# A fused adaLN, gated-delta attention and mixture-of-experts kernel: the gates computed in two halves, GpSimd's base products held back, constants moved later, idle products taken out, first tile loads addressed from registers

## The diff under test

- **Gates in halves.** Logits, exponentials, decays, their sums, rows and the token scalars are computed for 16 tiles at a time. The first half's gates stand on VectorE between the third and the fourth piece of `h_of`; the second half's decays, sums and rows stand inside the loop that makes M, after chunks 0 to 3.
- **GpSimd's base products wait** for `s_n1`, the normalising operations of the next piece.
- **Late constants.** `w_out_ga` is made ahead of the first join copies, and `region_bf`, `rev8`, the bounding of the second gate rows and `gb_diff` behind the last of VectorE's, ahead of the scan. The cleared right side of the elimination is written by GpSimd.
- **Idle products** are left out in the front and in the last four turns of the scan's loop; those ahead of the joins, and those after the routing totals, stay.
- **Tile loads.** SyncE reads the first four tile addresses before it waits for the last scatters; TensorE does the first tile's up product before it transposes the second tile.

```diff
+            def first_row(k):
+                return sp.value_load(sched_i[0:1, bass.ds(k, 1)], min_val=0, max_val=E * REGION)
+            def load_from(r, u):
+                sp.dma_start(tile_rows[u], bucket[bass.ds(r, P), :]).then_inc(s_load[u], 16)
+            def load(k, u):
+                load_from(first_row(k), u)
             sp.wait_ge(s_blank, 32)
             sp.wait_ge(s_rows, 1)
-            for r in range(RING):
-                n_sc = len(range(r, NCH, RING)) * B
-                sp.wait_ge(s_sc[r], 16 * n_sc)
-            def load(k, u):
-                r = sp.value_load(sched_i[0:1, bass.ds(k, 1)], min_val=0, max_val=E * REGION)
-                sp.dma_start(tile_rows[u], bucket[bass.ds(r, P), :]).then_inc(s_load[u], 16)
-            for u in range(UNROLL):
+            firsts = [first_row(u) for u in range(4)]
+            for n in range(NCH - RING, NCH):
+                sp.wait_ge(s_sc[n % RING], 16 * B * (n // RING + 1))
+            for u in range(4):
+                load_from(firsts[u], u)
+            for u in range(4, UNROLL):
                 load(u, u)
...
                 pool.wait_ge(s_h, g + 1)
+                pool.wait_ge(s_n1, min(g // 2 + 2, 4))
...
-            pool.wait_ge(s_tok, 1)
             pool.wait_ge(s_rk, NG)
             pool.wait_ge(s_base1, NG)
             for n in range(NCH):
+                pool.wait_ge(s_tok, 1 + n // (NCH // 2))
...
+            pool.wait_ge(s_mod, 2)
+            pool.memset(x_blk, 0.0).then_inc(s_xclear, 1)
+            pool.wait_ge(s_xclear, 1)
+            pool.memset(work[:, 1024:2048][:, 0:1024:Q + 1], 1.0).then_inc(s_xclear, 1)
+            pool.wait_ge(s_xclear, 2)
...
+            def gate_exps(h):
+                hs = half_tiles(h)
+                act.wait_ge(s_gz, h + 1)
+                act.activation(tok[:, 9:11, hs], tok[:, 9:11, hs], ACT.Exp, scale=-1.0)
+                link(act.activation(g_t0[:, hs], g_t0[:, hs], ACT.Exp, scale=-1.0))
+                act.activation(g_t0[:, hs], g_t0[:, hs], ACT.Ln, bias=one_t[:]).then_inc(s_ge, 1)
+            def decay_exps(h):
+                hs = half_tiles(h)
+                act.wait_ge(s_dec, h + 1)
+                act.activation(e_dec[:, hs], dec[:, hs], ACT.Exp)
+                act.activation(gam[:, hs], dec_sum[:, hs], ACT.Exp)
+                act.activation(d_dec[:, hs], g_t1[:, hs], ACT.Exp).then_inc(s_dece, 1)
+            def dec_t_copy(h):
+                act.wait_ge(s_dtp, h + 1)
+                act.activation(dec_t[h][:], dec_rows(h), ACT.Copy).then_inc(s_dt, 1)
             for i in range(4):
+                if i == 3:
+                    act.wait_ge(s_w, 16 * N_SMALL)
+                    act.activation(neg_a[:], alog[:], ACT.Exp).then_inc(s_nega, 1)
+                    gate_exps(0)
                 squares(i)
                 if i >= 2:
                     rkT_copy(i - 1)
...
-            act.wait_ge(s_w, 16 * N_SMALL)
-            act.activation(neg_a[:], alog[:], ACT.Exp).then_inc(s_nega, 1)
-            act.wait_ge(s_const, N_CONST)
-            act.wait_ge(s_gz, 1)
...
-            act.wait_ge(s_dtp, 1)
-            act.activation(dec_t[:], bank[4][0:3 * Q, 0:P], ACT.Copy).then_inc(s_dt, 1)
+            decay_exps(0)
+            dec_t_copy(0)
+            gate_exps(1)
...
+                if n == 2:
+                    decay_exps(1)
+                if n == 4:
+                    dec_t_copy(1)
...
+                    if g == groups[0]:
+                        normed.append(done(ins))
+                    else:
+                        ins.then_inc(s_n1, 1)
                 for j in range(2):
-                    after(normed[j])
+                    if j == 0:
+                        after(normed[j])
+                    else:
+                        dve.wait_ge(s_n1, i + 1)
...
-            bounded(2).then_inc(s_ga, 1)
+            bounded(2, work[:, 2048:3072]).then_inc(s_ga, 1)
             ln1_stats(2)
             h_of(1)
-            ln1_stats(3)
-            h_of(2)
-            h_of(3)
             dve.wait_ge(s_mod, 2)
             for b in range(B):
                 hi = bank[5 + 2 * b]
...
                 dve.tensor_scalar(mods[:, 4, b, :], hi[:, P:2 * P], 1.0, None, ALU.add)
                 ins = dve.tensor_copy(mods[:, 5, b, :], hi[:, 2 * P:3 * P])
             rows_there = done(ins)
-            dve.wait_ge(s_ga, 1)
             after(rows_there)
-            link(bounded(5))
-            dve.tensor_tensor(gb_diff[:], mods[:, 5, 1, :], mods[:, 5, 0, :], ALU.subtract)
+            dve.memset(dec3[:], 0.0).then_inc(s_hi, 1)
+            def gate_logits(h):
+                hs = half_tiles(h)
+                dve.wait_ge(s_logit, (h + 1) * NG // 2)
+                link(dve.tensor_tensor(z3[:, :, hs], logit_bank(h)[:, 0:3 * NT // 2].rearrange("p (t k) -> p k t", k=3),
+                                       nrm[:, hs].unsqueeze(1).to_broadcast([P, 3, NT // 2]), ALU.mult))
+                link(dve.tensor_scalar(z_alpha[:, hs], z_alpha[:, hs], dtb[:], None, ALU.add))
+                dve.scalar_tensor_tensor(g_t0[:, hs], z_alpha[:, hs], -1.0, z_alpha[:, hs], ALU.mult,
+                                         ALU.max).then_inc(s_gz, 1)
+                link(dve.tensor_scalar(g_t1[:, hs], z_alpha[:, hs], 0.0, None, ALU.max))
+            def decays(h):
+                hs = half_tiles(h)
+                dve.wait_ge(s_ge, h + 1)
+                link(dve.tensor_tensor(g_t1[:, hs], g_t1[:, hs], g_t0[:, hs], ALU.add))
+                dve.tensor_scalar(decay[:, hs], g_t1[:, hs], neg_a[:], None, ALU.mult).then_inc(s_decay, 1)
+                link(dve.tensor_scalar(tok[:, 9:11, hs], tok[:, 9:11, hs], 1.0, None, ALU.add))
+                link(dve.reciprocal(tok[:, 0:2, hs], tok[:, 9:11, hs]))
+                dve.tensor_tensor(beta_n[:, hs], beta[:, hs], nrm[:, hs], ALU.mult)
+            def sums(h):
+                hs = half_tiles(h)
+                dve.wait_ge(s_decp, h + 1)
+                dve.tensor_copy(dec[:, hs], decay_sums(h, 0))
+                dve.tensor_scalar(neg_dec[:, hs], decay_sums(h, 0), -1.0, None, ALU.mult)
+                link(dve.tensor_copy(dec_sum[:, hs], decay_sums(h, 1)))
+                dve.tensor_tensor(g_t1[:, hs], dec_sum[:, hs], dec[:, hs], ALU.subtract).then_inc(s_dec, 1)
+            def split(h):
+                hs = half_tiles(h)
+                link(dve.tensor_copy(dec3[:, 0, hs], dec[:, hs]))
+                link(dve.tensor_tensor(dec_res[:, 0, hs], dec[:, hs], dec3[:, 0, hs], ALU.subtract))
+                link(dve.tensor_copy(dec3[:, 1, hs], dec_res[:, 0, hs]))
+                link(dve.tensor_tensor(dec_res[:, 1, hs], dec_res[:, 0, hs], dec3[:, 1, hs], ALU.subtract))
+                dve.tensor_copy(dec3[:, 2, hs], dec_res[:, 1, hs]).then_inc(s_dec3, 1)
+            def token_scalars(h):
+                hs = half_tiles(h)
+                dve.wait_ge(s_dece, h + 1)
+                dve.tensor_tensor(beta_e[:, hs], beta[:, hs], e_dec[:, hs], ALU.mult).then_inc(s_tok, 1)
+            ln1_stats(3)
+            h_of(2)
+            dve.wait_ge(s_nega, 1)
+            dve.tensor_scalar(neg_a[:], neg_a[:], -1.0, None, ALU.mult).then_inc(s_nega, 1)
+            dve.wait_ge(s_nega, 2)
+            gate_logits(0)
+            h_of(3)
+            decays(0)
             dve.wait_ge(s_w, 16 * N_SMALL)
             dve.wait_ge(s_const, N_CONST)
-            dve.tensor_tensor(w_out_ga[:], w_out_sb[:].unsqueeze(1).to_broadcast([P, B, D]), mods[:, 2, :, :],
-                              ALU.mult)
-            dve.tensor_scalar(region_bf[:], iota8[:], float(REGION), float(P), ALU.mult, ALU.add)
-            dve.tensor_scalar(rev8[:], iota8[:], -1.0, float(E), ALU.mult, ALU.add).then_inc(s_mods, 1)
-            dve.wait_ge(s_mod, 2)
-            link(dve.memset(x_blk, 0.0))
-            dve.memset(work[:, 1024:2048][:, 0:1024:Q + 1], 1.0)
+            sums(0)
...
-            dve.wait_ge(s_nega, 1)
-            dve.tensor_scalar(neg_a[:], neg_a[:], -1.0, None, ALU.mult).then_inc(s_nega, 1)
-            dve.wait_ge(s_nega, 2)
-            dve.wait_ge(s_logit, NG)
-            link(dve.tensor_tensor(z3, bank[2][:, 0:3 * NT].rearrange("p (t k) -> p k t", k=3),
-                                   nrm[:].unsqueeze(1).to_broadcast([P, 3, NT]), ALU.mult))
...
+            gate_logits(1)
+            token_scalars(0)
...
+                if n == 0:
+                    decays(1)
+                if n == 1:
+                    sums(1)
+                if n == 2:
+                    split(1)
+                if n == 3:
+                    token_scalars(1)
...
             dve.memset(S[:, 0, :, :], 0.0).then_inc(s_S, 1)
+            dve.wait_ge(s_ga, 1)
+            dve.tensor_tensor(w_out_ga[:], w_out_sb[:].unsqueeze(1).to_broadcast([P, B, D]), mods[:, 2, :, :],
+                              ALU.mult).then_inc(s_mods, 1)
             def join64_copy(k):
...
                 join64_copy(k)
```

(94 more changed lines are left out.)

22 lines of the change are left out of this document (removed).

## The computation

```
mod = silu(c) @ wmod                      # six rows per batch: sa, ca, ga, sb, cb, gb; ga and gb bounded away from 0
h   = layernorm(x) * (1 + ca) + sa
x   = x + ga * (h + (gate * delta_rule(h)) @ W_out.T)
h   = layernorm(x) * (1 + cb) + sb
x   = x + gb * ffn(h)

delta_rule(h), per batch, in chunks of tokens:
  v = h @ W_write.T ; rk = h / |h| ; wk = rk shifted by one token
  gate, beta = sigmoid(h @ W_gate.T), sigmoid(h @ W_beta.T)
  decay = -exp(A_log) * softplus(h @ W_alpha.T + dt_bias)
  dec = cumsum(decay) in the chunk ; L = exp(dec_i - dec_j), lower triangle
  M = strict_lower((beta wk) @ wk.T * L) ; A = inv(I + M)
  v, wkcd = A @ (beta v), A @ (beta wk exp(dec))
  scan over chunks: v_new = v - wkcd @ S ; o = (rk exp(dec)) @ S + (rk @ wk.T * L) @ v_new
                    S = S exp(dec_last) + (wk exp(dec_last - dec)).T @ v_new

ffn(h): e = argmax(h @ centroids.T), alpha = sigmoid(the top affinity)
  y = h + relu(ln_e(h) @ w1[e].T + b1[e]) @ w2[e].T + b2[e] ; result alpha * y + (1 - alpha) * h
```

## The kernel as it stood

| what | before |
|---|---|
| time, median of 3 runs | 327.45 us (326.55 to 327.74) |
| the profiled execution | 327.68 us, span 325.5 us |
| busy, share of the span | PE 79%, DVE 76%, ACT 64%, POOL 48% |
| first bounding of the gate rows on VectorE, four operations | 17.82 to 19.15 us |
| second one, with GpSimd's products running | 46.90 to 51.39 us |
| granted clock, 20 to 30, 30 to 40, 40 to 50, 50 to 62 us | 0.50, 0.67, 0.56, 0.74 |
| granted clock, 62 to 84, 84 to 110, 150 to 230, 230 to 247 us | 0.91, 1.00, 0.89, 1.00 |
| loop that makes M | 62.11 to 83.8 us |
| the two products of a chunk with its keys, L1430, four instructions | 0.86 us at 63.14, 0.71 us at 72.31 |
| GpSimd's base products, 128x512 float32 | 1423 ns (L524) and 1276 ns (L526), eight of each |

### Profiler output for the unedited kernel

How to read it: one execution, slowest core, us unless ns; L and a number is a source line. 1 busy time by engine, 2 the same in 40 slices (tenths; PEclk the granted TensorE clock), 3 DMA queues, 4 the chain that set the end, 5 groups by cost and what they waited for, 6 DMA issues and landing times.

```text
span 325.5 us, 8062 instructions
## 1 busy us (share of the span) xinstructions
PE 257.5 (79%) x2167; PEld 216.4 (66%) x2168; DVE 248.1 (76%) x979; ACT 209.4 (64%) x729; POOL 156.1 (48%) x234
## 2 busy tenths in 40 slices
PE   0868297599666768999999988476899999999960
PEld 0325276477555557899989888341499999989950
DVE  3899997468899962379999999966178777777860
ACT  2086674399799942558897686563477777677720
POOL 6065562487486010033476766787034444444450
PEclk9965659599999967999999999857899999999995
DMA  7720000000000250000012722143323233333200
GB/s 199 193 83 1 0 2 0 0 3 1 0 0 4 62 198 2 2 0 3 19 52 70 275 81 69 41 141 111 85 76 99 83 95 90 99 85 90 81 30 0
DMA packets 20211, 20.57 MB, mean 63 GB/s; under 512 B 7616, under 2 KB 18116, under 8 KB 19920
## 3 DMA queue, kind: packets, MB, share of 16 engines
q1 hardware_dynamic: 17392, 13.78, 15.3%
q0 software_dynamic: 2784, 6.37, 5.5%
HBM read 12.56 MB, written 8.01 MB: 63 GB/s over the span
## 4 chain that ended last, share of the span: by engine, by line
PE 43%; DVE 27%; ACT 14%; issue 7%; DMA 3%; POOL 1%; SPq 1%; ACTq 1%; DVEq 0%
PE bank L1648 11%; PE bank L1658 10%; DVE h_all L886 5%; PE bank L1430 2%; ACT kd_all L710 2%; ACT wkbe_all L708 2%; ACT vb_all L717 2%; DMA x_all<-x 2%; PE bank L1526 2%; PE bank L1365 2%; PE bank L1533 2%; DVE ring L1085 2%; DVE h_all L894 1%; DVE h_all L891 1%; DVE st L871 1%
## 5 line engine op out<-in xcount | busy, mean ns | idle before, releaser
L606 POOL DMA_INDIRECT out<-h_all,vb_all x39 | 38.2, 978 | 52.7 <-DVE h_all L1304 51.2
L1658 PE MATMUL bank<-m_all,h_all 128*128 x312 | 42.3, 278 | 2.6 <-ACT h_all L837 1.2
L1648 PE MATMUL bank<-vb_all,rk_all 128*128 128x128 f32 x312 | 43.3, 282 | 0.0
L1283 DVE TENSOR_SCALAR h_all<-bank,b_sb 128x128 f32<-128x128 f32 x78 | 23.9, 347 | 24.5 <-PE bank L1648 18.0
L1658 PEld LDWEIGHTS bank<-m_all,h_all 128*128 128x128 f32 x312 | 37.9, 191 | 4.7 <-issue 4.6
L1648 PEld LDWEIGHTS bank<-vb_all,rk_all 128*128 128x128 f32 x312 | 37.8, 191 | 0.1
L589 POOL DMA_INDIRECT bucket<-work,slot_i x32 | 32.0, 1001 | 8.0 <-issue 7.7
L1365 PE MATMUL bank<-ones_bf,ident_bf 128*128 128x512 bf16 x93 | 32.0, 493 | 4.6 <-DVE h_all L894 2.3
L580 POOL TENSOR_TENSOR ring<-ring,mods 128x256 f32<-128x256 f32 x16 | 11.6, 726 | 43.7 <-DVE ring L1085 43.7
L830 ACT ACTIVATE vb_all<-bank,ln_b_sb,ln_g_sb 128x128 f32<-128x128 f32 x39 | 17.9, 459 | 20.5 <-PE bank L1640 18.1
L826 ACT ACTIVATE rk_all<-rkT_all 128x512 f32 x39 | 24.5, 633 | 6.7 <-issue 6.3
(11 more groups left out here) (253 smaller groups left out, 821.2 us busy)
## 6 DMA issues: line engine op xcount, KB each, us to landing
vb_all<-bucket SPq DMA_DIRECT2D x39, 130.0 KB, 2.1
x_all<-x SPq DMA_DIRECT2D x8, 256.0 KB, 5.4
rkT_all<-w_t SPq DMA_DIRECT2D x1, 2048.0 KB, 7.6
m_all<-w_t SPq DMA_DIRECT2D x1, 2048.0 KB, 8.5
bucket<-blank SPq DMA_DIRECT2D x1, 1040.0 KB, 5.7
out<-h_all,vb_all POOLq DMA_INDIRECT x39, 2.3
bucket<-work,slot_i POOLq DMA_INDIRECT x32, 2.8
h_all<-b SPq DMA_DIRECT2D x1, 512.0 KB, 4.3
```

Source lines behind the costliest of these rows:

```text
L606: pool.indirect_dma_start(out=out_rows, out_offset=bass.IndirectOffsetOnAxis(ap=tile_rows[u][:, COL_ID:COL_ID + 1].bitcast(U32), axis=0), ...
L1283: ins = dve.tensor_scalar(hidT[u % 2][:, c * P:(c + 1) * P], bank[2 + u % 2][:, c * P:(c + 1) * P], b1_sb[:, c:][:, bass.ds(e // P, 1)], 0 ...
L1648: ins = pe.matmul(bank[2 + 2 * half + u % 2][:, at * P:(at + 1) * P], w1_tile[:, u % 4, c * P:(c + 1) * P], zT[u % 2], start=True, stop=True)
L1658: ins = pe.matmul(bank[6 + u % 2][:, 0:D], hidT[u % 2][:, c * P:(c + 1) * P], w2_rows[:, c * D:][:, bass.ds(e, D)], start=(c == 0), stop=( ...
```

## Forecast, written ahead of the run

VectorE was taken to bound the front, then ScalarE after the change. Terms of -2 (front), +1 (late constants), -1 (drain) and -1.8 us (first load) gave -3.8 us, so 323.6 us, range 319.5 to 327.0 us.

## On the chip

The edit cost 1.9% of the run time.

The changed kernel takes 333.12 us (median of four, 331.13 to 335.55) against 327.06 us for the kernel before: a ratio of 1.0187 with a 95% interval of 1.0113 to 1.0261. It is about 6 us slower, where 3.8 us less was forecast. The profiled execution took 332.46 us with a span of 330.5 us, against 325.5 us. The mean granted clock fell from 0.89 to 0.855.

The account below looks back on a forecast made before the run.

Parts of the forecast that it names:

- The point on VectorE's stretched operations: Front: holding back GpSimd's products returns about 8 us of VectorE's time, most not reaching the end as ScalarE becomes the limit.
- The step on the loop's start: Last logits to the loop that makes M: 5 us of decays, sums and rows saved, 2 us of gain left.
- The slow clock: Front without idle products: low clock, last logits nearer 4 us than 2.17 us, and a slow start of the loop.
- The step that the second half's small operations hide in VectorE's idle time: Loop that makes M: the second half's small operations fit VectorE's idle time, leaving the front's 2 us gain whole.
- The late constants: Ahead of the scan's first new value: constants made later cost about 1 us, the bounding alone 1.3 us unhindered.
- Drain and loads: Drain: 1 us gained of 1.29 us idle products; first load: about 1.8 us from early address reads and first up product.
- The strongest counter-case: Loop that makes M: clock at half speed throughout, sixteen chunks at 1.7 us instead of 1.36 us, kernel about 329.5 us.

## Afterwards

### Why the prediction was wrong

**The main cause.** The change makes the kernel about 6 us slower (333.1 against 327.1 us) because the second half's gates were moved into the loop that makes M, as round trips between VectorE, TensorE and ScalarE. TensorE holds back chunk 2 until VectorE has done chunk 0 and the decays, and chunk 4 until the splits behind chunk 2. Chunks 0 to 4 took 9.0 us in place of 5.5 us. The same step hands GpSimd the second half's scalars only at 72.6 us, where all of them were there at 61.5 us, and behind them GpSimd has 16.3 us of work without a pause, 1.1 us of it newly moved to it. Both ended together, VectorE at 88.64 and GpSimd at 88.91 us, and the elimination started at 89.0 us in place of 84.7 us. That is 4.3 us of the 5.0 us by which the profiled spans differ. It was tested by lifting the two limits apart and together: with the round trips spread over more chunks the first four took 6.9 us, but the kernel stayed at 333.5 us; with GpSimd's clears and first copies moved into its wait alone it stayed at 333.2 us; with both it took 330.4 us, and the elimination started at 85.95 us. Counted from the loop's first product that start came after 21.9 us, against 24.4 us in the changed kernel and 20.3 us in the kernel before, so 2.5 us of 4.1 us were given back. The times themselves are less sharp: the ratio to the kernel before is 1.0110 [1.0037, 1.0182] with both and 1.0187 [1.0113, 1.0261] for the changed kernel. By that ratio 1.1% stays. Two other single edits gave about as much, the last copies put ahead of the first half's gate work (3.0 us) and the constants taken off the way to the scan (2.9 us); that all of them together would bring the kernel level with the one before, or under it, is not shown.

**The point on VectorE's stretched operations was right.** The forecast said that holding GpSimd back frees VectorE and that little of it would count, as ScalarE becomes the limit. Normalising a piece took 2.14 us (3.10 us for the third) against up to 6.14 us, and ScalarE still took up its last tile at 52.6 us, against 51.8 us. The Trainium skill's page "GPSIMD Engine Reference", section "Specifications", says that GpSimd's SBUF interfaces are shared with VectorE and contend with VectorE's two-port modes and with instructions that have two SBUF inputs. The traces agree that the two engines delay each other, and they show it both ways (they do not name a mode): VectorE's one-input normalising was stretched beside GpSimd's products before, and in the changed kernel GpSimd's first held-back product of a piece, now beside VectorE's two-input operations, took 3.35 to 3.41 us where it takes 1.27 us:

```profile
23.61 3.35 POOL L545 TENSOR_TENSOR wkbe_all<-h_all,mods 128x512 f32<-128x512 f32 x1 [17.11 <-DVE h_all L927]
27.04 1.27 POOL L547 TENSOR_TENSOR x_all<-x_all,wkbe_all 128x512 f32<-128x512 f32 x1
...
44.51 3.41 POOL L545 TENSOR_TENSOR wkbe_all<-h_all,mods 128x512 f32<-128x512 f32 x1 [4.56 <-DVE h_all L927]
```

**The step on the loop's start failed.** The forecast took 5 us of gate work off the way from the last logits to the loop and left 2 us of gain, as the clock would be low. The loop's first product on VectorE came 0.2 us later. The first half's gates did not vanish from the way; on VectorE they stood ahead of the copies of the last transposes, which then came at 57.17 us, when they could have come more than a microsecond earlier. Two of the splits' tiny operations took 1.12 us each beside GpSimd's products, where the same operation takes 0.17 us later (VectorE's timeline, changed kernel):

```profile
54.56 1.12 DVE L1013 TENSOR_TENSOR dec_res<-tok,dec 128x16 f32<-128x16 f32 x1
...
55.93 1.12 DVE L1015 TENSOR_TENSOR dec_res<-dec_res,dec 128x16 f32<-128x16 f32 x1
...
57.17 1.48 DVE L1038 COPY rkT_all<-bank 128x512 f32<-128x512 f32 x2
...
70.81 0.17 DVE L1013 TENSOR_TENSOR dec_res<-tok,dec 128x16 f32<-128x16 f32 x1
```

With the copies put ahead of that work the loop started at 60.68 us in place of 62.35 us and the kernel took 330.1 us, 3.0 us less. The slow clock was foreseen in kind: the granted clock was 0.50 all the way from 20 to 68 us, and the last logits took 3.59 us against 2.17 us.

**The step that the second half's small operations hide in VectorE's idle time was the one that cost most.** The term was set at nothing and measured 3.5 us in the loop. Two things were missed. The first is who waits for whom: TensorE took the second half's sum products ahead of chunk 2 and its row product ahead of chunk 4, so each chunk behind them waited for small operations of VectorE (0.2 us each) and for the way there and back. With the same operations spread over more chunks the loop took 2.1 us less, which is the price of their place. The second is that the idle time was not there: over these four chunks VectorE was idle for 1.8 us in the kernel before, and the operations took 2.6 us. The 1.4 us that stayed with the spread loop fit that, but were not taken apart further.

**The late constants** were set at 1 us, and that was nearly right: from the transpose behind the elimination to the first new value the changed kernel took 0.7 us more than the kernel before, and 0.8 us more than with the constants moved into an idle stretch of the front. That edit gave back 2.9 us in all (330.2 us), as the first step of the scan also fell from 5.89 to 4.26 us, with the clock at 1.00 in place of 0.71. This second part is no cost of the change: the kernel before, with no constants in that place, also took 5.89 us for the step at a clock of 0.71. The Trainium skill's page "TensorE: Matmul & The Clock Gate", section "What's actually happening", says that the clock is set by how busy the array has lately been. No run here tells which wait of TensorE's decides it at this step, and the cause stays open.

**Drain and loads** were to give 2.8 us and gave nothing: the way from the first new value to the end is 198.6 us before and 198.7 us after. The two lots of idle products that stood on the chain in the drain, 1.29 us each, brought nothing by going: TensorE's eighteen products behind the routing schedule start 99.06 us after the first new value before and 99.00 us after. Counted from the first new value, SyncE issued the first load 0.8 us earlier, and the first tile's copy came 0.5 us earlier, held by those eighteen idle products, which took 6.03 us at a clock of 0.67 and ended at 236.82 us. Then the new order of the first two tiles cost 0.8 us: TensorE waits for ScalarE's copy of the second tile before its up product, and the third tile's up product came 0.35 us later than before. Idle products put back in the drain made no difference that could be measured (332.3 against 332.1 us, both with those of the front).

**The strongest counter-case named the wrong mechanism.** It had the clock at half speed through the whole loop, 329.5 us in all (its own terms, 323.6 us and sixteen times 0.34 us, give 329.0 us). The clock was at 0.50 until about 71 us, but chunks 4 to 15 took 12.87 us against 12.89 us, and with the front's idle products back the first four chunks still took 8.2 us at a clock of 0.91 to 0.94, the kernel 332.1 us. So about 0.8 us of these chunks' 9.0 us go with the clock, and not the 3.5 us that they had grown.

### What to carry to other kernels

Before you slip small work into a pipelined loop "for free", draw its hand-overs between engines chunk by chunk: idle time on the engine that does it says nothing of an engine that waits for it in order. Add up the idle time of just those chunks as well, not that of the whole loop. Put each consumer two or more chunks behind its producer, and look at every engine that receives the result late, not only at the loop. When two engines end together ahead of a stage, lifting either alone may show nothing, as it did here; lift both before you drop the theory.

### What was not expected of the hardware

- A two-input VectorE operation on 16 columns took 1.12 us in place of 0.17 us beside GpSimd's products of 512 columns.
- The idle products of the front are worth 0.7% in the kernel before (329.7 us without them, interval of the ratio 1.0035 to 1.0111), while the changed kernel with them put back is not shown to differ (1.0148 [1.0119, 1.0177] against 1.0187 [1.0113, 1.0261]): there they took 3.43 us of the chain themselves.
- The changed kernel's runs lie 4.4 us apart (331.13 to 335.55 us), those of the kernel before 1.2 us in the same comparison.
- The first step of the scan took 4.26 us in one kernel, with TensorE at full clock, and 5.89 us at a mean of 0.71 in the kernel before and in the changed one, with the same number of TensorE instructions (67).
